# New step orders in the first and last stage of a four-stage attention kernel, with semaphore clears on SyncE and other loads at the start

### Which function is being tuned?

```python
# L0: cross attention (16 heads of 16) and MLP
h   = layer_norm(x) * ln1_w + ln1_b
q, k, v = h @ q_w + q_b, ctx @ k_w + k_b, ctx @ v_w + v_b
p   = softmax(q k^T / sqrt(16), masked where key_mask is false)
hid = x + (p v) @ cproj_w + cproj_b
x   = hid + gelu_tanh((layer_norm(hid) * ln2_w + ln2_b) @ fc_w + fc_b) @ proj_w + proj_b
# L1: a recurrent block (token shift, scan over 64 steps, group norm, feed-forward)
# L2: two cross attentions (16 heads of 128), each x = x + attention(layer_norm(x), ctx),
#     then an MLP (256 -> 1024 -> 256), x = x + mlp(layer_norm(x))
# L3: attention of 32 query heads over 8 key heads of 8
s   = (x @ Wq + bq) k^T / sqrt(8) + mask
y   = softmax(s) v @ Wo + bo + x
out = layer_norm(y) * gamma + beta
```

### What was edited?

In L0 and the last stage the lists of steps are put in another order, and two long steps of VectorE are each cut in two. The layer norm is cut into statistics and scaling, and the addition of eps goes from VectorE to GpSimd. In L0, the mask of every sequence goes to all 128 partitions in runs of 4096 bytes, the first context tile is loaded ahead of it, and the bias rows (`rows`) are loaded in the stage and awaited at first use. The clears of the next stage's semaphores go from GpSimd, first trip, to SyncE, last trip but one; those of L0 are shared by four engines. In the cross stage the zeroing of `pT` and the first low parts of the weights are placed later, with waits at their first use. The lead that a step has is the number in front of it.

```diff
-CONSTS_IN = 64
+CONSTS_IN = 48
@@ helpers
+    def ln_root(self, pool, ln, s, n, eps=1e-5):
+        pool.wait_ge(s.mv, NP * n + NP)
+        self.nc.gpsimd.nop(nofuse=True)
+        self.nc.gpsimd.tensor_scalar(ln.ve[:], ln.mv[:, :, 1], eps, None, ALU.add).then_inc(s.ve, 1)
+        self.ln_rstd(pool, ln, s, n)
+
-    def ln_normalise(self, dve, ln, s, src, dst, n, eps=1e-5):
+    def ln_statistics(self, dve, ln, s, src, n):
...
-        dve.wait_ge(s.mv, NP * n + NP)
-        v.tensor_scalar(ln.ve[:], ln.mv[:, :, 1], eps, None, ALU.add).then_inc(s.ve, 1)
+
+    def ln_scaled(self, dve, ln, s, src, dst, n):
+        v = self.nc.vector
         dve.wait_ge(s.rstd, n + 1)
...
-    def start_counts(self, nc):
-        for s, _ in self.sems:
-            nc.gpsimd.sem_clear(s)
-        for s, per in self.sems:
+    def start_counts(self, engine, share=slice(None)):
+        for s, per in self.sems[share]:
+            engine.sem_clear(s)
             if per:
-                nc.gpsimd.sem_inc(s, per)
+                engine.sem_inc(s, per)
@@ L0, SyncE
-            def load_mask(i):
+            def load_first(i):
                 if first_trip(i):
-                    for b2 in range(2):
-                        src = dram["key_mask"].rearrange("(n t) k -> t n k", t=2)[b2]
-                        sp.dma_start(key_mask[64 * b2:64 * b2 + 64, :, :],
-                                     src.partition_broadcast(64)).then_inc(mask_in, 16)
+                    sp.dma_start(ctxT[:], cv[0]).then_inc(ctx_loaded, 16)
+                    sp.dma_start(key_mask[:], dram["key_mask"].rearrange(
+                        "(n t) k -> (n t k)", t=2).partition_broadcast(P)).then_inc(mask_in, 16)
+                    sp.dma_start(pr.rows[:], dram["rows"][0, 0:HELD_ROWS].partition_broadcast(P)
+                                 ).then_inc(pr.rows_in, 16)
...
+            def clear_following(i):
+                if isinstance(i, int) and i == TRIPS - 1:
+                    following.start_counts(nc.sync)
...
-            pr.staggered(sp, [(3, load_x), (3, load_mask), (2, load_ctx), (2, load_res),
-                              (1, load_following), (0, store)])
+            pr.staggered(sp, [(3, load_x), (3, load_first), (2, load_ctx), (2, load_res),
+                              (0, clear_following), (1, load_following), (0, store)])
@@ L0, GpSimd
-            def clear_following(i):
-                if first_trip(i):
-                    following.start_counts(nc)
-                    nc.gpsimd.sem_inc(next_cleared, 1)
-
             pr.staggered(pool, [
-                (0, residual), (0, mlp_residual), (0, mlp_rstd), (2, front_rstd),
-                (1, normalise(0)), (1, normalise(1)),
-                (1, clear_following)])
+                (0, mlp_rstd), (2, front_rstd), (1, normalise(0)), (1, normalise(1)),
+                (1, residual), (1, mlp_residual)])
@@ L0, ScalarE: the late weights (wo, wfc, wproj) are issued when the first three are in
+            act_e.wait_ge(weights_in, 16 * 3)
@@ L0, VectorE
             pr.staggered(dve, [
-                (0, mlp_norm), (1, keys), (1, values(0)), (0, mlp_weighted),
-                (1, softmax_in(0)), (1, softmax_in(1)), (2, front_norm), (1, softmax_sum(0)),
-                (1, softmax_sum(1)), (2, front_weighted), (2, mask_in_place), (1, values(1)), (0, mlp_out),
-                (1, hidden)])
+                (0, mlp_norm), (1, values(0)), (0, mlp_norm_scaled), (0, mlp_weighted),
+                (1, keys), (2, front_norm), (1, masked(0)),
+                (2, front_norm_scaled), (1, shifted(0)), (1, masked(1)), (1, shifted(1)),
+                (1, softmax_sum(0)), (1, softmax_sum(1)), (1, values(1)), (0, mlp_out),
+                (2, front_weighted), (2, mask_in_place), (1, hidden)])
@@ L0, TensorE (values also awaits weights_in and ctx_loaded)
             pr.staggered(pe, [
-                (1, queries), (1, keys), (0, mlp_turn), (1, values(0)), (1, scores(0)),
-                (1, values(1)), (0, mlp_up(0)), (1, scores(1)), (0, mlp_up(1)), (0, mlp_up(2)),
-                (0, mlp_up(3)), (0, mlp_down(0)), (0, mlp_down(1)), (2, front_turn),
-                (1, turn(0)), (1, turn(1)), (1, attend), (1, output)])
+                (1, values(0)), (1, keys), (0, mlp_turn), (1, queries), (0, mlp_up(0)),
+                (1, scores(0)), (0, mlp_up(1)), (1, scores(1)), (0, mlp_up(2)), (0, mlp_up(3)),
+                (1, values(1)), (0, mlp_down(0)), (0, mlp_down(1)), (1, turn(0)), (1, turn(1)),
+                (1, attend), (2, front_turn), (1, output)])
@@ cross stage, GpSimd: the two memsets of pT go behind rstd in the first trip
-            staggered_halves(pool, [(2, rstd), (1, normalise(0)), (1, normalise(1)),
-                                    (2, ctx_for_v), (1, residual), (3, ctx_for_k),
-                                    (None, clear_following)])
+            staggered_halves(pool, [(2, rstd), before_half(2)(zero), (1, normalise(0)), (1, normalise(1)),
+                                    (2, ctx_for_v), (1, residual), (3, ctx_for_k)])
@@ last stage, GpSimd
-                (2, mlp_residual), (1, residual), (1, normalise(0)), (1, normalise(1)),
+                (1, residual), (2, mlp_residual), (1, normalise(0)), (1, normalise(1)),
                 (0, final), (3, mlp_rstd)])
@@ last stage, VectorE
-                (1, softmax_in(0)), (1, softmax_in(1)), (1, softmax_sum(0)), (1, values),
-                (1, softmax_sum(1)), (2, mlp_out), (2, keys), (0, final_norm), (3, mlp_norm),
-                (3, mlp_weighted), (1, final)])
+                (1, masked(0)), (1, shifted(0)), (1, masked(1)), (1, shifted(1)),
+                (1, softmax_sum(0)), (1, values), (1, softmax_sum(1)), (2, mlp_out),
+                (0, final_norm), (3, mlp_norm), (0, final_norm_scaled), (2, keys),
+                (3, mlp_norm_scaled), (3, mlp_weighted), (1, final)])
@@ last stage, TensorE
-                (1, scores(0)), (2, mlp_up(0)), (2, mlp_up(1)), (1, values), (1, scores(1)),
-                (2, mlp_up(2)), (2, mlp_up(3)), (2, mlp_down(0)), (2, mlp_down(1)), (2, keys),
+                (1, scores(0)), (2, mlp_up(0)), (2, mlp_up(1)), (1, scores(1)), (2, mlp_up(2)),
+                (1, values), (2, mlp_up(3)), (2, mlp_down(0)), (2, mlp_down(1)), (2, keys),
                 (1, turn(0)), (2, turn_x3), (2, queries), (1, turn(1)), (1, attend),
                 (3, mlp_turn), (1, output)])
@@ build: the load of rows is gone from here, and each engine clears a quarter
+                first.start_counts(nc.vector, slice(0, None, 4))
...
-                first.start_counts(nc)
+                first.start_counts(nc.gpsimd, slice(1, None, 4))
...
+                first.start_counts(nc.scalar, slice(2, None, 4))
...
+                first.start_counts(nc.tensor, slice(3, None, 4))
```

More of the change, by code:

```diff
@@ L308, in load_ctx @@
             def load_ctx(i):
+                if first_trip(i):
+                    return
                 sp.wait_ge(v_ps, 2 * i)
@@ L335, in front_rstd @@
             def front_rstd(i):
-                pr.ln_rstd(pool, ln, ln_s, i)
+                pr.ln_root(pool, ln, ln_s, i)
             def residual(i):
+                if first_trip(i):
+                    pool.wait_ge(pr.rows_in, 16)
                 pool.wait_ge(res_loaded, 16 * (i + 1))
@@ L352, in mlp_rstd @@
             def mlp_rstd(i):
-                pr.ln_rstd(pool, ln2, ln2_s, i)
+                pr.ln_root(pool, ln2, ln2_s, i)
             def mlp_residual(i):
@@ L427, in mask_in_place @@
                 if first_trip(i):
[L428 to L431, removed]
+                    dve.wait_ge(mask_in, 16)
+                    for b2 in range(2):
+                        own = slice(64 * b2, 64 * b2 + 64)
+                        nc.vector.tensor_scalar(
+                            mask_add[own, :, :],
+                            key_mask[own, :].rearrange("p (n t k) -> p n t k", t=2, k=S)[:, :, b2, :],
+                            MASKED, -MASKED, ALU.mult, ALU.add).then_inc(mask_ready, 1)
+                    dve.wait_ge(mask_ready, 2)
+                    dve.wait_ge(pr.rows_in, 16)
                     dve.wait_ge(zeroed, 1)
@@ L436, in front_norm, with front_norm_scaled @@
                 dve.wait_ge(xnT_ps, i)
-                pr.ln_normalise(dve, ln, ln_s, x_in, xn, i)
+                pr.ln_statistics(dve, ln, ln_s, x_in, i)
+            def front_norm_scaled(i):
+                pr.ln_scaled(dve, ln, ln_s, x_in, xn, i)
             def front_weighted(i):
@@ L469, in values, with masked @@
                 return step
-            def softmax_in(t):
+            def masked(t):
                 def step(i):
@@ L479, in step, with shifted @@
                     ).then_inc(s_masked, 1)
+                return step
+            def shifted(t):
+                def step(i):
                     dve.wait_ge(s_masked, 2 * i + t + 1)
@@ L507, in mlp_norm, with mlp_norm_scaled @@
                 dve.wait_ge(hnT_ps, i)
```

(73 more changed lines are left out.)

20 lines of the change are left out of this document (3 added, 17 removed).

### What does the profiler show before the change?

How to read it: one execution, slowest core, us unless ns; L and a number is a source line. 1 busy time by engine, 2 the same in 40 slices (tenths; PEclk the granted TensorE clock), 3 DMA queues, 4 the chain that set the end, 5 groups by cost and what they waited for, 6 DMA issues and landing times. The chain is left out here.

```text
span 3806.7 us, 79455 instructions
## 1 busy us (share of the span) xinstructions
PE 3486.9 (92%) x30080; PEld 3063.9 (80%) x30080; DVE 2414.2 (63%) x4233; ACT 1449.6 (38%) x2677; POOL 1248.6 (33%) x1155
## 2 busy tenths in 40 slices
PE   5888868999985999999999999999999997999996
PEld 4777755666664999999999999999999996777775
DVE  4666637888873555555555555555655554888886
ACT  2333323444332334443333434444333342444443
POOL 1222215766762222222222222222222221333433
PEclk9999988999997999999999999999999998999998
DMA  2111110000002111121111211112111112111110
GB/s 82 33 33 33 36 52 17 17 24 25 17 20 75 31 44 33 33 89 34 33 33 41 84 36 39 33 33 67 56 33 33 40 37 60 36 34 43 33 43 18
DMA packets 174262, 151.76 MB, mean 40 GB/s; under 512 B 51712, under 2 KB 169312, under 8 KB 174048
## 3 DMA queue, kind: packets, MB, share of 16 engines
q1 hardware_dynamic: 169376, 144.49, 12.6%
q10 hardware_dynamic: 4800, 6.10, 0.5%
HBM read 121.19 MB, written 29.36 MB: 40 GB/s over the span
## 5 line engine op out<-in xcount | busy, mean ns | idle before, releaser
L1892 DVE TENSOR_TENSOR x_oT_lo<-psum,x_oT_hi 128x512 fp32r<-128x512 f32 x256 | 177.1, 692 | 258.2 <-ACT x_oT_hi L1761 258.2
L1755 ACT COPY x_pT<-psum 64x256 f32<-64x256 f32 x256 | 93.9, 367 | 620.7 <-PE psum L1998 616.0
L1683 POOL TENSOR_TENSOR x_pn<-x_sc,x_rs 128x512 f32<-128x512 f32 x128 | 134.3, 1049 | 577.2 <-DVE x_rs L1866 577.2
L1740 ACT ACTIVATE x_qT<-psum,x_bq_scaled 128x256 f32<-128x256 f32 x512 | 214.7, 471 | 161.4 <-PE psum L1920 161.4
L160 PE MATMUL psum<-l_wproj,l_act 128*128 128x256 f32 x1024 | 229.6, 382 | 29.7 <-ACT l_act L2229 14.9
L1732 ACT ACTIVATE x_kT<-psum,cols 128x256 f32<-128x256 f32 x512 | 214.7, 470 | 106.9 <-PE psum L1920 105.3
L906 POOL TENSOR_TENSOR l_m<-l_rT,l_st 128x512 f32<-128x512 f32 x128 | 202.2, 1599 | 140.7 <-DVE l_st L1163 118.2
L160 PEld LDWEIGHTS psum<-l_wproj,l_act 128*128 128x128 f32 x1024 | 191.9, 190 | 67.4 <-ACT l_act L409 21.3
L2012 PE MATMUL psum<-x_pT,x_v 128*128 128x128 f32 x2048 | 238.9, 275 | 1.7 <-DVE x_pT L1885 1.7
L1851 DVE TENSOR_REDUCE x_mx<-psum 128x8 f32<-128x520 f32 x128 | 88.9, 694 | 233.3 <-PE psum L1977 233.3
L2012 PEld LDWEIGHTS psum<-x_pT,x_v 128*128 128x128 f32 x2048 | 234.2, 192 | 2.1 <-issue 1.9
(11 more groups left out here) (266 smaller groups left out, 9011.9 us busy)
## 6 DMA issues: line engine op xcount, KB each, us to landing
x_ctxT<-in_ctxT SPq DMA_DIRECT2D x64, 256.0 KB, 2.7
scratch<-l_outt SPq DMA_DIRECT2D x32, 256.0 KB, 2.2
l_x_in<-scratch SPq DMA_DIRECT2D x32, 256.0 KB, 2.8
l_x_res<-scratch SPq DMA_DIRECT2D x32, 256.0 KB, 3.1
x_x_in<-scratch SPq DMA_DIRECT2D x32, 256.0 KB, 2.9
cross_part<-x_outt SPq DMA_DIRECT2D x32, 256.0 KB, 2.4
x_x_res<-cross_part SPq DMA_DIRECT2D x32, 256.0 KB, 3.4
x_x_in<-cross_mid SPq DMA_DIRECT2D x32, 256.0 KB, 3.0
```

What stands on the lines that cost most here:

```text
L1683: nc.gpsimd.tensor_tensor(pn[t][:], sc[t][:, :, 0:S], rs[:, t, :].unsqueeze(2).to_broadcast([P, H, S]), ALU.mult).then_inc(p_ready, 1)
L1740: nc.scalar.activation(qT[:, h, :], bank(PS, 4 + h // 2, [2, T])[:, h % 2, :], ACT.Identity, bias=bq_scaled[:, hs, h:h + 1], scale=SCALE). ...
L1755: nc.scalar.copy(dst, src).then_inc(pT_ready[1], 1)
L1892: nc.vector.tensor_tensor(oT[1][part], bank(PS, (5, 6, 7, 0)[n], [4, P]), oT[0][part].bitcast(F32), ALU.subtract).then_inc(o_lo, 1)
```

### How long did it take before?

| | |
|---|---|
| time, median of 3 runs | 3808.85 us (3803.37 to 3809.57) |
| the profiled execution | 3808.84 us, its span 3806.7 us |
| granted TensorE clock, mean | 0.971 |
| busy: TensorE, VectorE, ScalarE, GpSimd | 92%, 63%, 38%, 33% |
| 0 to 30 us: TensorE busy; DMA share | 10.07 us; 0.68 |
| 30 to 60 us: TensorE busy | 13.83 us |
| L0, 120 to 200 us: TensorE, VectorE busy | 71.27 us, 57.44 us of 80 |
| last stage, 3440 to 3520 us: TensorE, VectorE busy | 73.32 us, 68.20 us of 80 |

### What was predicted before the run?

TensorE was taken to bound both changed stages, so only its gaps could be won: 18 us in L0, 10 us in the last stage, 20 us at starts, together 48 us, less 4 us for replacement waits: 3765 us, range 3740 to 3792.

### Did it help?

Faster: a run takes 1.5% less time than it did.

The changed kernel takes 3750.28 us (median of 4 runs, 3748.72 to 3754.12) against 3807.15 us (median of 4 runs, 3803.37 to 3809.57): 56.9 us less, a ratio of 0.9853 with a 95% interval of 0.9836 to 0.9870. The profiled executions have spans of 3806.7 and 3752.3 us, 54.4 us apart; that of the changed kernel is the longest of its four, at a mean granted clock of 0.973 against 0.975 and 0.976.

The account below looks back on a forecast made before the run.

Parts of the forecast that it names:

- The gaps of L0: TensorE's waits in L0's steady trips: the new order wins a net 1.2 us a trip, 18 us.
- The gap ahead of output: L0 trip, TensorE: most of the 0.81 us there is filled by front transposes taking about 0.66 us.
- that ahead of the first up product: L0 trip, TensorE: the 0.47 us wait there is covered by the queries.
- the transposes of the MLP's norm: L0 trip, TensorE: only values and keys now stand ahead, so the 0.35 us wait grows to about 1.2 us.
- Ahead of attend: L0 trip, TensorE: the 0.50 us wait goes, since the second value step comes earlier on VectorE.
- Ahead of the down product: L0 trip, TensorE: the wait for the last gelu is covered by the second value product, about 0.4 us.
- the 0.71 us ahead of the transposes: Last stage: final norm's statistics ahead of the keys let GpSimd begin at once; the gap mostly goes, 10 us.
- The clears ahead of L0: Start of L0: GpSimd's clears hold the first stage until 8.38 us; sharing them by four engines saves about 4 us.
- The first context tile: Start of L0: the tile TensorE awaits until 24.17 us comes about 4 us earlier.
- The next stage's clears in the first trip: L0's first trip: they hold GpSimd 10.21 us ahead of the first residual; about 5 us of that reaches TensorE.
- The second and third stage: Starts of these stages: the same clears and the setup waits give perhaps 7 us.
- The risk that did not come: Last stage: VectorE behind GpSimd's root, next keys behind it; each trip grows 2 us. Chance of slower by over 0.2%: 0.07.

### Why was the prediction right, and where its sum was not?

The forecast was 3765 us, with 3740 to 3792 as its range; 3750.28 us was measured. Direction and range held, and of the 48 us summed, 28 were put into the trips and 20 into the starts. The traces have it the other way round: 20.9 us in the trips and 36.5 us in the starts, less 3.0 us that the cross stage and the end took longer, which makes the 54.4 us between the spans. So part of the fit is luck: the trips were given 7 us too much, the starts 16 us too little.

**The main cause.** The largest part are the new lists of L0, with eps added on GpSimd. With the old lists and the old place of eps put back alone the kernel took 3775.37 us, 25 us of the 57, of which its trace shows 21.2 us by the last output of L0; its L0 needed 457.2 us from first to last output, against 440.9 us with them and 458.3 us in the kernel before. TensorE is the engine that is nearly always busy there, and the lists put other products where it had waited: its waits summed to 3.3 us a trip before and to 1.9 us after. How much the list of TensorE, that of VectorE or the place of eps gives by itself was not measured. Second are the clears of semaphores, which held GpSimd for 10 us in the first trip and the whole first stage until 8.4 us; with them back on GpSimd at their old place the kernel took 3771.54 us, 21 us more, of which a trace accounts for 16.3 us up to the first output of the cross stage. With the loads of the start put back alone it took 8.7 us more, with the lists of the last stage put back alone 7.7 us more. The parts undone one by one sum to 21 + 25 + 9 + 8 = 63 us, more than the 57 us of all together, and not all of that is shown. One overlap is: the first stage had two gates. With only the clears back on GpSimd its first memset started at 8.4 us, with the loads back and so the bias rows awaited again it started at 9.2 us, with neither at 3.95 us, so undoing either one costs the same 4.4 or 5.3 us. It shows at the first output of L0: lists, clears and loads undone one by one delay it by 4.9, 10.8 and 7.6 us, 23.3 us in sum, and all together by 18.8 us, 4.5 us less.

**The gaps of L0: the total right, with three of its terms, and luck in the rest.** The prediction gave 1.2 us a trip and 18 us; the 15 distances shrank by 1.16 us each, 17.4 us. The gap ahead of output, most of which the front transposes were to fill, fell from 0.80 to 0.22 us a trip, and that ahead of the first up product from 0.47 us to nothing, as forecast. The price was seen too: the transposes of the MLP's norm, with fewer products ahead of them and eps added on GpSimd, wait 1.1 us and not 0.35; 1.2 us was forecast. Two terms were off in opposite ways, and that they nearly cancel is luck. Ahead of attend (probabilities times values) the 0.50 us were to vanish; 0.43 us stayed, since a wait for ScalarE's copy of `pT` (0.30 us of it) came up behind the one for the values. Ahead of the down product the second value product was given 0.4 us; it covered nearly all of 0.92 us. A gap that the forecast did not name, 0.29 us ahead of the scores, went as well. The waits so fell by 1.5 us a trip in the stretches read. Over the 15 distances TensorE was idle for 33.1 us and not 53.5, which is 1.36 us a trip, and busy for 407.8 us and not 404.8, which takes 0.20 us of that back: 1.16 us.

**The last stage: the mechanism right, the size not.** This is a step that failed: "the 0.71 us ahead of the transposes should mostly go: 10 us". The gap went, but the time did not. The output product behind the transposes waits for ScalarE's copy of `oT`, which starts when attend ends and takes 0.58 us. The transposes had only come late beside that copy, and from the copy's start to the product 1.16 us became 0.71 us. With a little given back elsewhere in the trip a trip got 0.3 us shorter when measured by putting the lists and eps back alone (544.8 to 540.3 us for 15 distances), so some 4.5 us came of the 10. A gap is worth what it exceeds the next wait behind it, and that wait was in the trace.

**The starts: 20 us forecast, 36.5 us in the traces.**
- The clears ahead of L0, shared by four engines, were given 4 us. The block began 5.4 us sooner, since SyncE and ScalarE issue their first loads at 2.95 us and not at 8.38, but the computing engines had this only because the wait for the bias rows went as well. The prediction read the clears as the only gate; in the kernel before the bias rows, issued at 2.15 us and 5.9 us on their way, came in at about 8.1 us, just ahead of the clears' end.
- The first context tile was given 4 us. With all loads of the start put back alone the first output of L0 came 7.6 us later; that holds the wait for the bias rows too. TensorE waited 7.01 us there for the context tile. What made it late was its issue more than its flight: SyncE issued it at 18.94 us in that run, at 17.80 us in the kernel before and at 3.38 us in the changed one. In the first two the mask and the next tile of `x` are issued ahead of it, and the mask's two transfers hold SyncE for 7.69 and 4.18 us; in the changed kernel the mask comes behind it and holds SyncE for 0.47 us. Transfers and sizes in the first 30 us of the kernel before and, below, of the changed one; the columns are count, size of one, and median us from issue to landing:

```profile
l_key_mask<-in_key_mask SPq DMA_DIRECT2D x2, 128.0 KB, 9.9
```

```profile
l_key_mask<-in_key_mask SPq DMA_DIRECT2D x1, 512.0 KB, 6.5
```

  Four times the bytes of one of the old mask transfers land in two thirds of its time, and there are 396 packets under 512 bytes in those 30 us and not 4480. What else is under way differs between the two: with the old loads put back in the changed kernel the old mask transfers took 16.0 us. The Trainium skill (DMA: Bandwidth & Descriptors, Why small descriptors are slow) puts such a penalty down to a fixed cost of every packet and descriptor. These traces agree in direction, with 9.9 and 16.0 us against 6.5 us, and do not separate the two costs.
- The next stage's clears in the first trip were given 5 us; with them at their old place the first `hid` came 5.0 us later beyond what the block's start explains (10.4 less 5.4 us).
- Not foreseen: L0's lists also shorten its first trips, 4.9 us up to the first output.
- The second and third stage were given 7 us together and show 10.1 and 6.0 us up to their first outputs. In L1 the clears are 3.8 to 5.4 us of the 10.1, by the two kernels that have all clears back on GpSimd. The other 5 us or so go with TensorE's clock. Busy times by stretch of the kernel before, at L1's start, the clock third from the end:

```profile
545.00:575.00 30.00, 11.63 (x38) 6.15 (x39) 9.63 (x30) 3.22 (x8) 7.57 (x16) 0.55 0.31 91
575.00:605.00 30.00, 24.70 (x97) 16.67 (x96) 16.53 (x27) 7.04 (x14) 14.07 (x18) 0.73 0.04 10
```

  and of the changed kernel at the same work:

```profile
508.00:538.00 30.00, 16.07 (x52) 9.61 (x52) 9.97 (x31) 4.41 (x8) 11.88 (x24) 0.60 0.32 90
538.00:568.00 30.00, 24.61 (x135) 16.35 (x135) 21.03 (x35) 9.06 (x20) 13.55 (x15) 0.94 0.03 9
```

  With the clears back at their old place the second stretch still has 0.89, so the clears alone do not force the 0.73. With L0's old lists back, from the last output of L0 to the first `mo` of L1 it is 104.2 us against 101.5, with a granted clock of 0.83 between 590 and 620 us, where the changed kernel has 0.94 at the same work (568 to 598 us). Whether the change brings such stretches about, by when it lets L1 begin, or they fell so by chance in the one trace that there is of each kernel, is open.
- In the cross stage the 6 us of the start come from its reordering: from the last `mo` of L1 to the first output of the cross stage it is 83.1 us with the reordering undone alone, 77.2 us with it. The median does not show them: with it undone the kernel took 3750.11 us against 3750.28.

**The risk that did not come.** The prediction feared that VectorE would sit behind GpSimd's root with the next keys behind it, 2 us a trip. It does sit there, 34.4 us over 16 trips against 13.0 before, 2.03 us in the trip read. But its wait for the other root, that of the MLP's norm, fell from 29.6 to 3.4 us over the 16 trips, so that both together are 37.8 us and not 42.6: the wait moved and did not grow. And the keys had time to spare: in the trip read `k_blk` is done at 3413.7 us and the next scores product starts about 4 us later. SyncE's clears at the end of L0 cost nothing that shows: from the last output of L0 to the first load of L1 it is 3.3 us in both traces.

### What carries over to other kernels?

Before a gap on the limiting engine is counted, look for the next wait behind it: the gap is worth only what it exceeds that one. Work that is done once (clearing semaphores, waiting for constants) has its price where it stands in its engine's list, and several such gates can hide each other, so undo or remove them together. Where one bound engine runs through a fixed list, put products that are ready ahead of each product that waits for another engine's result, and price the wait that loses its cover.

### What did the runs show of the hardware?

The cross stage, whose code is the same in all eight kernels but for its start and the place of the clears, had one of three lengths from its first output to its last: 1897.3 and 1897.8 us, 1902.4 and 1902.7 us, and 1905.1 to 1905.5 us in four traces. They go with how often TensorE's granted clock fell behind the exchanges of weights, about 400, 880 and 1360 us in, where TensorE stood idle for up to 3.5 us in 40. In stretches of 40 us, two were below full clock in the shortest, four in the middle and five or six in the longest kind, at means of 0.91 to 0.98, mixes of the full 2.4 GHz and the lower 1.2 GHz. The same exchange kept the full clock in one trace and lost it in another. The lengths are 8 us apart, more than some parts of this change make, so a gain of 6 us at a stage's start can be missing at its end. There is one trace of each kernel, so the runs do not show which length a kernel has in its other executions.
